# First stage's softmax: exp, sums and scaling moved ahead of the transposes, the ones products taken out

## What was changed

The scores of a round are exponentiated, summed and scaled while the queries still lie on the partitions, before the transposes. The maximum is taken in two halves of eight heads. For the first half (`ea`) ScalarE does one exp for each head with the negated maximum as its bias and writes the sum of each; for the second half GpSimd adds the maximum and ScalarE does one exp over eight heads (`eb`), whose sums VectorE takes with a reduction. VectorE inverts the sums (`ra`, `rb`, 128x8 each), GpSimd multiplies each half by them. The transposes then wait for the scaled halves, ScalarE copies them out instead of exponentiating, the products with ones are gone, and so are VectorE's 128x256 reciprocal and multiplication. `ah` now reads the product's PSUM bank: ScalarE rounds from it, and VectorE instead of GpSimd takes the rest.

```diff
 
 
     SLOTS = [
-        [("ah2", -1), ("sc0", 0), ("ta3", -1), ("tb3", -1), ("th0", -1), ("v", 0), ("fTa1", -2), ("xb1", -1), ("pv3", -1)],
-        [("ah3", -1), ("sc1", 0), ("ta0", 0), ("fTb1", -2), ("tb0", 0), ("y1", -2), ("f0", -1), ("o1", -1), ("n1", -1), ("xT", 1), ("fr0", -1), ("wy1", -2), ("fs0", -1), ("pv0", 0)],
-        [("ah0", 0), ("sc2", 0), ("ta1", 0), ("q0", 1), ("tb1", 0), ("k", 1), ("fTa0", -1), ("th1", -1), ("fTb0", -1), ("xb0", 0), ("pv1", 0)],
-        [("ah1", 0), ("sc3", 0), ("ta2", 0), ("y0", -1), ("tb2", 0), ("kl", 1), ("f1", -1), ("o0", 0), ("q1", 1), ("n0", 0), ("fr1", -1), ("wy0", -1), ("fs1", -1), ("pv2", 0)],
+        [("ah2", -1), ("sc0", 0), ("ta3", -1), ("tb3", -1), ("ea0", 0), ("th0", -1), ("v", 0), ("ra0", 0), ("eb0", 0), ("fTa1", -2), ("xb1", -1), ("rb0", 0), ("pv3", -1)],
+        [("ah3", -1), ("sc1", 0), ("ta0", 0), ("fTb1", -2), ("tb0", 0), ("y1", -2), ("ea1", 0), ("f0", -1), ("ra1", 0), ("o1", -1), ("n1", -1), ("eb1", 0), ("xT", 1), ("fr0", -1), ("rb1", 0), ("wy1", -2), ("fs0", -1), ("pv0", 0)],
+        [("ah0", 0), ("sc2", 0), ("ta1", 0), ("q0", 1), ("tb1", 0), ("ea2", 0), ("k", 1), ("ra2", 0), ("fTa0", -1), ("th1", -1), ("eb2", 0), ("fTb0", -1), ("xb0", 0), ("rb2", 0), ("pv1", 0)],
...
-        att_rounded, att_ready = sig("att_rounded", NR), sig("att_ready", NR)
+        att_rounded = sig("att_rounded", NR)
...
-        scored, masked, max_found, shifted = (sig(n, NR) for n in ("scored", "masked", "max_found", "shifted"))
-        den_inverted = sig("den_inverted", NR)
+        scored, masked, shifted, summed = (sig(n, NR) for n in ("scored", "masked", "shifted", "summed"))
+        max_found, exped, sum_inverted, normed = (sig(n, 2 * NR) for n in ("max_found", "exped", "sum_inverted", "normed"))
...
-                pe.wait_ge(*shifted(j, n + 1))
+                pe.wait_ge(*normed(j, 2 * n + (s[1] == "b") + 1))
...
                 bank = fill(j, "pv%d" % n)
                 pe.wait_ge(*out(j, "tb%d" % n, 1))
                 pe.wait_ge(*out(j, "v"))
-                pe.wait_ge(ones_set.sem, 3)
-                for den in range(2):
-                    for e in range(2):
-                        for r in range(4):
-                            left = (2 * r + e) * WIDE + (1 - e) * HD
-                            w = ones[:, (1 - e) * HD:(1 - e) * HD + WIDE] if den else v_pad[par][:, n // 2, left:left + WIDE]
-                            mm = nc.tensor.matmul(bank[32 * r:32 * r + 32, den * 2 * T:den * 2 * T + 2 * T].rearrange("p (c t) -> p c t", c=2), w,
-                                                  probsT[n % 2][:, 4 * r + e:4 * r + 4:2, :], start=(e == 0), stop=(e == 1), skip_group_check=True)
+                for e in range(2):
+                    for r in range(4):
+                        left = (2 * r + e) * WIDE + (1 - e) * HD
+                        mm = nc.tensor.matmul(bank[32 * r:32 * r + 32, 0:2 * T].rearrange("p (c t) -> p c t", c=2), v_pad[par][:, n // 2, left:left + WIDE],
+                                              probsT[n % 2][:, 4 * r + e:4 * r + 4:2, :], start=(e == 0), stop=(e == 1), skip_group_check=True)
                 mm.then_inc(*ring.filled.up())
 
             def step(j, par, s):
@@ -546,7 +542,7 @@
                 elif s[0] == "o":
                     bank = fill(j, s)
                     pe.wait_ge(w_split.sem, 2)
-                    pe.wait_ge(*att_ready(j, 2 * g + 2))
+                    pe.wait_ge(*out(j, "pv%d" % (2 * g + 1)))
                     for c in range(KC):
                         for n, (a, w) in enumerate(((att_hi, wo_hi), (att_hi, wo_lo), (att_lo, wo_hi))):
...
@@ -617,7 +613,7 @@
                     for b in range(2):
                         bank = take(act, j, s, b)
                         at = 8 * (s[1] == "b") + 4 * b
-                        nc.scalar.activation(probsT[n % 2][:, at:at + 4, :], bank.rearrange("p (h t) -> p h t", h=4), ACT.Exp).then_inc(*emptied["act"].up())
+                        nc.scalar.activation(probsT[n % 2][:, at:at + 4, :], bank.rearrange("p (h t) -> p h t", h=4), ACT.Copy).then_inc(*emptied["act"].up())
...
+                elif s[:2] in ("ea", "eb"):
+                    n, b = g, int(s[1] == "b")
+
+                    if b:
+                        act.wait_ge(*shifted(j, n + 1))
+                        ins = nc.scalar.activation(S[n % 2][:, 8:RH, :], S[n % 2][:, 8:RH, :], ACT.Exp)
+                    else:
+                        act.wait_ge(*max_found(j, 2 * n + 1))
+                    for h in () if b else range(8):
+                        ins = nc.scalar.activation(S[n % 2][:, h, :], S[n % 2][:, h, :], ACT.Exp, bias=negmax[n % 2][:, h:h + 1], accum_out=esum[n % 2][:, h:h + 1])
+                    ins.then_inc(*exped.up())
                 elif s[:2] == "ah":
                     if (j + -1).exists():
                         act.wait_ge(*full(j + -1, "o%d" % (g // 2)))
-                    act.wait_ge(*out(j, "pv%d" % g))
+                    bank = take(act, j, "pv%d" % g)
                     half_ = slice(2 * (g % 2), 2 * (g % 2) + 2)
-                    nc.scalar.activation(att_hi[g // 2][:, half_, :], attT[g // 2][:, half_, :], ACT.Copy).then_inc(*att_rounded.up())
+                    nc.scalar.activation(att_hi[g // 2][:, half_, :], bank[:, 0:2 * T].rearrange("p (c t) -> p c t", c=2), ACT.Copy).then_inc(*att_rounded.up())
...
                     dve.wait_ge(*masked(j, n + 1))
-                    nc.vector.tensor_reduce(negmax[n % 2][:, :], S[n % 2][:, :, :], AX.X, ALU.max, negate=True).then_inc(*max_found.up())
+                    for b in range(2):
+                        nc.vector.tensor_reduce(negmax[n % 2][:, 8 * b:8 * b + 8], S[n % 2][:, 8 * b:8 * b + 8, :], AX.X, ALU.max, negate=True)\
+                            .then_inc(*max_found.up())
+                elif s[:2] in ("ra", "rb"):
+                    n, b = g, int(s[1] == "b")
+                    dve.wait_ge(*exped(j, 2 * n + b + 1))
+                    if b:
+                        nc.vector.tensor_reduce(esum[n % 2][:, 8:RH], S[n % 2][:, 8:RH, :], AX.X, ALU.add).then_inc(*summed.up())
+                        dve.wait_ge(*summed(j, n + 1))
+                    nc.vector.reciprocal(erec[n % 2][:, 8 * b:8 * b + 8], esum[n % 2][:, 8 * b:8 * b + 8]).then_inc(*sum_inverted.up())
...
-                elif s[:2] == "pv":
-                    n, g = g, g // 2
-                    if (j + -1).exists():
-                        dve.wait_ge(*att_ready(j + -1, 2 * g + n % 2 + 1))
-                    bank = take(dve, j, s)
-                    nc.vector.reciprocal(rec[:, :], bank[:, 2 * T:4 * T]).then_inc(*den_inverted.up())
-                    dve.wait_ge(*den_inverted(j, n + 1))
-                    nc.vector.tensor_tensor(attT[g][:, 2 * (n % 2):2 * (n % 2) + 2, :], bank[:, 0:2 * T].rearrange("p (c t) -> p c t", c=2),
-                                            rec[:, :].rearrange("p (c t) -> p c t", c=2), ALU.mult).then_inc(*emptied["dve"].up())
+                elif s[:2] == "ah":
+                    half_ = slice(2 * (g % 2), 2 * (g % 2) + 2)
+                    dve.wait_ge(*att_rounded(j, g + 1))
+                    bank = take(dve, j, "pv%d" % g)
+                    nc.vector.tensor_tensor(att_lo[g // 2][:, half_, :], bank[:, 0:2 * T].rearrange("p (c t) -> p c t", c=2),
+                                            att_hi[g // 2][:, half_, :].bitcast(F32), ALU.subtract).then_inc(*emptied["dve"].up())
...
             def step(j, par, s):
                 g = int(s[-1]) if s[-1].isdigit() else 0
                 if s[:2] == "sc":
-                    n = g
-                    pool.wait_ge(*max_found(j, n + 1))
-                    nc.gpsimd.tensor_tensor(S[n % 2][:, :, :], S[n % 2][:, :, :], negmax[n % 2][:, :].unsqueeze(2).to_broadcast([P, RH, T]), ALU.add)\
+                    n, late = g, slice(8, RH)
+                    pool.wait_ge(*max_found(j, 2 * n + 2))
+                    nc.gpsimd.tensor_tensor(S[n % 2][:, late, :], S[n % 2][:, late, :], negmax[n % 2][:, late].unsqueeze(2).to_broadcast([P, RH - 8, T]), ALU.add)\
                         .then_inc(*shifted.up())
-                elif s[:2] == "ah":
-                    half_ = slice(2 * (g % 2), 2 * (g % 2) + 2)
-                    pool.wait_ge(*att_rounded(j, g + 1))
-                    nc.gpsimd.tensor_tensor(att_lo[g // 2][:, half_, :], attT[g // 2][:, half_, :], att_hi[g // 2][:, half_, :].bitcast(F32), ALU.subtract)\
-                        .then_inc(*att_ready.up())
+                elif s[:2] in ("ra", "rb"):
+                    n, b = g, int(s[1] == "b")
+                    heads = slice(8 * b, 8 * b + 8)
+                    pool.wait_ge(*sum_inverted(j, 2 * n + b + 1))
+                    nc.gpsimd.tensor_tensor(S[n % 2][:, heads, :], S[n % 2][:, heads, :], erec[n % 2][:, heads].unsqueeze(2).to_broadcast([P, 8, T]), ALU.mult)\
+                        .then_inc(*normed.up())
                 elif s[:2] == "fs":
```

(10 more changed lines are left out.)

## The program it belongs to

```python
def _gqa_forward(hidden_state, encoder_hidden_state, encoder_attention_mask, Wq, bq, Wk, bk, Wv, bv, Wo, bo, gamma, beta):
    ...
    q = q.reshape(b, l, KVH, GROUPS, HD).transpose(0, 2, 3, 1, 4)
    k = k.reshape(b, s, KVH, HD).transpose(0, 2, 1, 3)
    v = v.reshape(b, s, KVH, HD).transpose(0, 2, 1, 3)
    scale = 1.0 / jnp.sqrt(jnp.asarray(HD, q.dtype))
    scores = jnp.einsum('bkgld,bksd->bkgls', q, k) * scale
    scores = scores + encoder_attention_mask[:, :, None, :, :]
    attn = jax.nn.softmax(scores, axis=-1)
    out = jnp.einsum('bkgls,bksd->bkgld', attn, v)
    out = out.transpose(0, 3, 1, 2, 4).reshape(b, l, H)
    out = out @ Wo + bo
    x = out + hidden_state
    ... # layer norm
```

## Baseline

| | before |
|---|---|
| time, median of 3 runs | 1645.08 us (1642.73 to 1694.37) |
| span of the profiled execution, slowest core | 1655.1 us |
| spans of the eight cores in it | 1624.1 to 1655.1 us |
| TensorE busy (matmul) | 1355.3 us, 82% |
| TensorE weight loads busy | 909.8 us, 55% |
| VectorE busy | 985.8 us, 60% |
| GpSimd busy | 677.2 us, 41% |
| ScalarE busy | 572.1 us, 35% |

### Profiler output for the unedited kernel

How to read it: one execution, slowest core, us unless ns; L and a number is a source line. 1 busy time by engine, 2 the same in 40 slices (tenths; PEclk the granted TensorE clock), 3 DMA queues, 4 the chain that set the end, 5 groups by cost and what they waited for, 6 DMA issues and landing times. The chain is left out here.

```text
span 1655.1 us, 26131 instructions; the slowest of 8 cores (1624.1 to 1655.1 us)
## 1 busy us (share of the span) xinstructions
PE 1355.3 (82%) x10372; PEld 909.8 (55%) x10372; DVE 985.8 (60%) x1028; ACT 572.1 (35%) x1152; POOL 677.2 (41%) x430
## 2 busy tenths in 40 slices
PE   3888898888889899888899886487877676578998
PEld 3666666666666666666666664255665533343333
DVE  2778777777777778778878874142645622561000
ACT  2243443444453453444444443212333211111000
POOL 0465564564474565565555554113544300321000
PEclk9799999999999999999999998697989788698888
DMA  5120210110110110110110003063001100700000
GB/s 146 55 68 14 74 61 1 55 42 13 55 45 12 55 52 5 55 54 3 55 55 17 14 26 102 1 218 115 27 1 35 56 26 22 247 1 0 0 0 26
DMA packets 42166, 79.03 MB, mean 48 GB/s; under 512 B 5632, under 2 KB 13056, under 8 KB 41408
## 3 DMA queue, kind: packets, MB, share of 16 engines
q1 hardware_dynamic: 42048, 77.36, 14.6%
HBM read 70.01 MB, written 7.34 MB: 47 GB/s over the span
## 5 line engine op out<-in xcount | busy, mean ns | idle before, releaser
L827 POOL TENSOR_TENSOR a_S<-a_S,a_negmax 128x2048 f32<-128x2048 f32 x64 | 233.6, 3650 | 172.7 <-DVE a_negmax L731 172.7
L494 PE MATMUL a_pR<-a_ident,a_S 128*128 128x128 f32 x1024 | 150.5, 287 | 49.2 <-DVE a_attT L770 34.4
L494 PEld LDWEIGHTS a_pR<-a_ident,a_S 128*128 128x128 f32 x1024 | 113.7, 145 | 85.1 <-DVE a_attT L770 36.6
L768 DVE RECIPROCAL a_rec<-a_pR 128x256 f32<-128x256 f32 x64 | 111.9, 1748 | 61.1 <-PE a_pR L508 61.1
L676 ACT ACTIVATE a_f<-a_pS,a_nmax 128x512 f32<-128x512 f32 x128 | 86.3, 686 | 177.5 <-DVE a_nmax L802 177.5
L731 DVE TENSOR_REDUCE a_negmax<-a_S 128x16 f32<-128x2048 f32 x64 | 146.3, 2286 | 2.2
L727 DVE SCALAR_TENSOR_TENSOR a_S<-a_pS,s_Wfr 128x2048 f32<-128x2048 f32 x64 | 145.9, 2280 | 1.4 <-PE a_pS L484 1.1
L620 ACT ACTIVATE a_probsT<-a_pR 128x512 f32<-128x512 f32 x256 | 136.8, 598 | 12.9 <-PE a_pR L494 12.3
L836 POOL TENSOR_TENSOR a_f<-a_f,a_fden 128x2048 f32<-128x2048 f32 x32 | 115.2, 3601 | 17.3 <-DVE a_fden L805 17.3
L584 PE MATMUL a_pR<-a_ident,a_f 128*128 128x128 f32 x512 | 73.9, 285 | 48.7 <-DVE a_q_lo L744 26.6
L646 ACT ACTIVATE a_att_hi<-a_attT 128x256 fp32r<-128x256 f32 x64 | 26.8, 418 | 238.9 <-DVE a_attT L770 189.0
(11 more groups left out here) (253 smaller groups left out, 2990.6 us busy)
## 6 DMA issues: line engine op xcount, KB each, us to landing
s_Wfk<-x_T SPq DMA_DIRECT2D x16, 512.0 KB, 6.6
a_xl<-x SPq DMA_DIRECT2D x32, 256.0 KB, 4.0
a_cl<-ctx SPq DMA_DIRECT2D x32, 256.0 KB, 4.3
s_Wfk<-ctx_T SPq DMA_DIRECT2D x8, 512.0 KB, 4.3
s_Wfr<-ctx_T SPq DMA_DIRECT2D x8, 512.0 KB, 4.7
c_fc_w<-L_xattn_fc_w SPq DMA_DIRECT2D x1, 4096.0 KB, 18.2
c_proj_w<-L_xattn_proj_w SPq DMA_DIRECT2D x1, 4096.0 KB, 30.8
s_Wfr<-mask_Bx1xSxS_ff SPq DMA_DIRECT2D x16, 128.0 KB, 6.3
```

The lines of the kernel that those rows point to most:

```text
L494: mm = nc.tensor.transpose(bank[:, i * T:i * T + T], S[n % 2][:, 8 * (s[1] == "b") + 4 * b + i, :], ident[:, :])
L768: nc.vector.reciprocal(rec[:, :], bank[:, 2 * T:4 * T]).then_inc(*den_inverted.up())
L827: nc.gpsimd.tensor_tensor(S[n % 2][:, :, :], S[n % 2][:, :, :], negmax[n % 2][:, :].unsqueeze(2).to_broadcast([P, RH, T]), ALU.add)\
```

## Expected

TensorE was taken to bound the first stage; of about 1.0 us saved a round, 64 us in all, about 2 us a pair over 16 pairs was expected to remain, 32 us: 1612 us, range 1565 to 1672.

## Measured

New time over old: 1.021, so slower.

| | before | changed |
|---|---|---|
| time, median | 1642.73 us (3 runs, 1635.46 to 1645.08) | 1674.14 us (4 runs, 1670.49 to 1678.15) |
| ratio | | 1.021, 95% interval 1.0175 to 1.0246 |
| span of the profiled execution, slowest core | 1655.1 us | 1668.8 us |
| the same, median of 8 cores | 1628.7 us | 1660.8 us |
| end of the first stage (ScalarE's last copy of wy), median of 8 cores | 1065.0 us | 1096.6 us |

The account below looks back on a forecast made before the run.

Parts of the forecast that it names:

- The longer way from scores to transposes eats the microsecond in the slots with theta and k: First stage, slots with theta and k: the way grown to exp, inversion and scaling uses up the microsecond gained a round.
- TensorE sets the pace, so its products with ones are worth 1.0 us a round: First stage: TensorE bounds it; losing the products saves about 1.0 us a round, 64 us if nothing takes their place.
- Without VectorE's 2.2 us between a product and the next scores the other slots shorten: First stage, slots without theta or k: most of the microsecond a round remains, since VectorE's 2.2 us of work goes.
- The costs of the operations: Each round: eight exps 2.8 us, late exp 1.07, GpSimd's scaling of two halves 3.6, VectorE's sums 1.15.
- The rival named for slower: First stage: ScalarE's 2.8 us block delays theta and k, banks come free 1.5 us later each round: 1680 us; slower 0.17.

## Afterwards

### Why the prediction was wrong

It forecast 1612 us (1565 to 1672), a gain of about 32 us. The kernel took 1674 us, a loss of some 30 us. Each pair of batches has four slots, one for each round of 16 heads; the first also has theta and v, the second the attention map f0 of the second layer, the third k and q, the fourth the map f1. A slot's length is taken from one start of scores to the next.

**The main cause of the outcome.** Of each pair's fourth round of heads, the half whose exp ScalarE does late reached TensorE 4.3 us after TensorE was ready for it, once in every pair of batches, and TensorE's granted clock then stood at 0.50 for another 3 to 9 us. With nothing changed but the order of that slot (this exp ahead of the exps of f1, the inversions and its sums directly behind the maximum of f1), the kernel took 1614 us instead of 1674, and a pair 59.6 us instead of 63.2. No operation of VectorE, ScalarE or GpSimd took much longer than planned; this half's steps stood in three in-order queues behind work that had nothing to do with it.

**"The longer way from scores to transposes eats the microsecond in the slots with theta and k." This is the step that turned the sign: right in place, far off in size.** It made a balance of nothing in both slots. The slot with theta and v grew by 2.5 us, from a mean of 14.4 to 16.9, and the one with k by 0.8, from 16.7 to 17.5. The estimate counted durations along the way and asked of each engine only whether its load fits; it did not put the late half's steps into the queues. In the pair that was looked at, the exp of the fourth round's late half could have started at about 648.0 us, when ScalarE fell idle, and started at 652.9, behind the exps of f1; its sums started at 656.6 on VectorE and its scaling at 658.7 on GpSimd.

**"TensorE sets the pace, so its products with ones are worth 1.0 us a round." This step failed too.** It was read off a busy share of 447 of 500 us. Taken out of the kernel before, with nothing else changed, these products gave 27 us of their 64. Put back into the changed kernel, they left the end of the first stage where it was (1095.7 us, without them 1096.6 us). Slots that contain an attention map f of the second layer end on a chain (scores, scaling, maximum, maximum of f, exps of f, next scores): with the products gone from the kernel before, the fourth slot kept its 16.16 us and TensorE only waited longer for the exps, 1.86 us instead of 1.01, and the second fell by 0.3 us, where the two without an f fell by 0.9 and 0.6. The Trainium skill's page "Perfetto Trace Analysis", in "Identifying the Most-Contended Engine", says that the busy share of matmuls is not a good measure of how close one is to the roofline, and points to the share of the weight loads: in the same 500 us of the kernel before these fill 317 us where the matmuls fill 447. The 27 of 64 us agree that the 447 overstated what TensorE holds back; the waits for other engines, not the pipelining that the page has in mind, are the reason shown here.

**The clock was left out.** After the 4.34 us of idle time TensorE was granted the lower of its two levels, and eight transposes took 1.97 us instead of 1.09. With TensorE kept at work on unused products during the wait, the clock stayed at 1.00, the slot took 15.7 us instead of a mean of 16.9, and the kernel took 1652 us instead of 1674. So between a quarter and a third of the loss against the moved order is the clock (14.6 of 59 us by the end of the first stage, 22 of 60 us by the times, of which one side has two runs) and the rest the late arrival. Against the kernel before, the clock explains next to nothing in this slot, for it fell there too: behind a wait of 2.14 us for VectorE the slot took a mean of 14.4 us, and 13.3 in the pairs in which the clock stayed up, so about 1.2 us of each kernel's first slot are the clock, and the 2.5 us between the two are not. The Trainium skill's page "TensorE: Matmul & The Clock Gate", in "HAM oscillation — how this bites in real kernels", tells of a kernel that loses the clock anew at every wait between bursts; the trace agrees, with 0.50 granted after the wait, here for another engine's result and there for a DMA.

**"Without VectorE's 2.2 us between a product and the next scores the other slots shorten." Half right.** The fourth slot fell from 16.2 to 14.2 us, twice what was forecast; the second stayed (14.5 and 14.6 us). That VectorE's 2.2 us are the reason was not tested by a run of its own; the products with ones are not, as the fourth slot kept its length without them. The sum of the four is +2.5, +0.1, +0.8 and -2.0 us, a pair 1.4 us longer where 2 us less were forecast. Over sixteen pairs that is some 22 us; the stage ended 31.6 us later, as the first two pairs and the end of the stage lost more than the pairs between them.

**The costs of the operations were right.** The eight exps with sums take 3.07 us (forecast 2.8), the late exp 1.06, GpSimd's scaling 1.90 each half (1.8), the sums 1.2 (1.15). **The rival named for slower** (ScalarE's block delays everything, 1680 us) came near the time, but it is the smaller cause: with the eight exps made one, 1.8 us a round less, the first stage ended 28.7 us earlier, yet a pair still took 61.5 us and TensorE still waited 4.33 us for the fourth round's late half. Changing the order, with all of ScalarE's work left in, brought the stage's end 59 us forward.

**A number that came near by luck.** With the moved order the kernel took 1614 us, beside the forecast of 1612. The slots did not come as forecast: against the kernel before they changed by -1.5, +0.4, +0.8 and -1.9 us, where 0, -1, 0 and -1 were expected. The sums, -2.2 and -2, agree without the steps agreeing.

What stays open: the first slot of the changed kernel varies between 16.4 and 19.0 us at the same wait. The trace shows that its length goes with how long the low clock lasts behind the wait (2.8 to 4.5 us, 16.4 to 16.7; about 9 us, 18.8 to 19.0), and with the clock held up by unused products it was 15.7 us in every pair. Why the clock returns sooner in one pair than in the next, no run isolated. GpSimd's added load, about 1.1 us a round, has no run of its own either: it stands in the way from sums to transposes with 1.90 us for each half.

### What to carry to other kernels

Where engines take one shared list in order, follow each new step to its place in every queue, and compare the time at which its result appears with that at which the consumer is ready; loads that fit say nothing about that. Before counting work removed from the busiest engine as gain, look at its waits one by one: a slot that ends on another engine's chain keeps its length. When a step is added to a chain, give it a place directly behind what it depends on, ahead of independent work, and try that order first: here one line of the list was worth 60 us. And look at more than one pair before a stretch is taken for typical: the pair read here had the low clock for over 8 us behind the wait, and only 8 of 104 had it so long.

### What the hardware showed that was not expected

- A wait of 4.34 us of TensorE was followed by 2.8 to 9.3 us at a granted clock of 0.50, by 8.35 us in the stretch shown, in which it was busy throughout; the same stretch of work after 0.73 us of idle time ran at 1.00. In the kernel before, a wait of 2.14 us at this place was followed by 0.50 in 83 of 104 cases and by 1.00 in the other 21.
- More work on TensorE left the time as it was: 64 us of products added to the stage moved its end by -0.9 us in the changed kernel (1096.6 to 1095.7 us) and by +6 us in the one with the moved order (1037.5 to 1043.5 us).
- ScalarE's exp with a sum over 128 columns takes 0.385 us from start to start, reading of the sum included, and one over 1024 columns 1.145 us and 0.19 us for the reading: eight small ones cost 3.07 us, one large one about 1.24 us from its start to the next instruction's.
